# Scores in two parts with larger tiles, and small matmuls interleaved with projections, in a gated linear attention step

### What does this kernel compute?

```python
def step(Smat, inp):
    qt, kt, vt, gt = inp
    Smat = Smat * jnp.exp(gt)[..., None] + kt[..., None] * vt[..., None, :]
    o = jnp.einsum('...k,...kv->...v', qt, Smat)
    return (Smat, o)
...
q = jnp.einsum('mbtd,dk->mbtk', tx, w_q).reshape(NUM_MEM, b, cap, NUM_HEADS, HDK) * scale
k = jnp.einsum('mbtd,mdk->mbtk', tx, w_k).reshape(NUM_MEM, b, cap, NUM_HEADS, HDK)
v = jnp.einsum('mbtd,mdk->mbtk', tx, w_v).reshape(NUM_MEM, b, cap, NUM_HEADS, HDV)
...
o_mem = jnp.moveaxis(_gla(to_t(q), to_t(k), to_t(v), to_t(gk)), 0, 2)
o_rout = _reconstruct(o_mem, trunc, sorted_idx, rw, mask, b, s0)
```

### What was edited?

Scores are computed in two parts of 256 tokens, and decayed queries are made in two parts as well. In a chunk, the late 32 queries meet all 64 keys in one matmul (weights 32 x 64, 32 columns moving) and the early 32 queries meet the early 32 keys in another (weights 32 x 32, 32 columns moving); before, the early keys met all 64 queries (64 columns moving) and the late keys the late 32 queries. Heads are now the innermost loop. In the loop step the updates move behind the first half of the next group's values, in front of the gate; the second half of the values stands between the two parts of the scores. Outputs take the masked scores' part first and the states' part second. The indirect transfers wait for other events of the step.

```diff
@@ scatter_slot (gather_slot is changed in the same way)
-                pool.wait_ge(d_u, s)
+                pool.wait_ge(d_o, s)
                 scatter(b, 0, 3)
-                pool.wait_ge(d_o, s)
-                scatter(b, 3, 6)
-                pool.wait_ge(d_q, s + 1)
-                scatter(b, 6, 8)
+                pool.wait_ge(d_s, 2 * s + 1)
+                scatter(b, 3, 5)
+                pool.wait_ge(d_s, 2 * s + 2)
+                scatter(b, 5, 7)
+                pool.wait_ge(d_u, s + 1)
+                scatter(b, 7, 8)
@@ ScalarE's loop
             softplus(0)
             decays(0)
+            values(0, 0)
             for s in range(NG):
...
-                values(s, 0)
...
                 if routed(s + 2):
                     rows_in(s + 2, 1)
+                if s + 1 < NG:
+                    values(s + 1, 0)
@@ VectorE
             def masked(g):
-                dve.wait_ge(d_s, g + 1)
+                dve.wait_ge(d_s, 2 * g + 2)
...
-                nc.vector.scalar_tensor_tensor(qd[:, :], bank[6], float(HDK) ** -0.5, eq[:, :],
-                                               ALU.mult, ALU.mult).then_inc(d_qd, 1)
+                for part in range(2):
+                    t = slice(CAP * part, CAP * part + CAP)
+                    nc.vector.scalar_tensor_tensor(qd[:, t], bank[6][:, t], float(HDK) ** -0.5, eq[:, t],
+                                                   ALU.mult, ALU.mult).then_inc(d_qd, 1)
@@ TensorE
-            def scores(g):
-                pe.wait_ge(d_qd, g + 1)
...
-                for j, h, c, lo in product(range(TB), range(NH), range(2), range(2)):
-                    lo = lo * CH // 2
-                    s = slice(P * j + CH * c + lo, P * j + CH * c + lo + CH // 2)
-                    t = slice(P * j + CH * c + lo, P * j + CH * c + CH)
-                    to = slice(CH * c + lo, CH * c + lo + CH // 2)
-                    r = slice(HDK * h, HDK * h + HDK)
-                    ins = mm(bank[h][to, CH * j + lo:CH * j + CH], kd[r, s], qd[r, t])
+            def scores(g, part):
+                pe.wait_ge(d_qd, 2 * g + part + 1)
...
+                early, late = slice(0, CH // 2), slice(CH // 2, CH)
+                for j, c in product((2 * part, 2 * part + 1), range(2)):
+                    at = lambda a: slice(P * j + CH * c + a.start, P * j + CH * c + a.stop)
+                    to = lambda a: slice(CH * j + a.start, CH * j + a.stop)
+                    both = slice(0, CH)
+                    for h in range(NH):
+                        r = slice(HDK * h, HDK * h + HDK)
+                        mm(bank[h][CH * c:CH * c + CH, to(late)], kd[r, at(both)], qd[r, at(late)])
+                    for h in range(NH):
+                        r = slice(HDK * h, HDK * h + HDK)
+                        ins = mm(bank[h][CH * c:CH * c + CH // 2, to(early)], kd[r, at(early)], qd[r, at(early)])
                 ins.then_inc(d_s, 1)
@@
             def outputs(g):
+                pe.wait_ge(d_am, g + 1)
+                for j in range(TB):
+                    for i in range(2):
+                        for c, h in ((0, i), (1, 3 - i), (1, 1 - i), (0, 2 + i)):
+                            s = slice(CH * c, CH * c + CH)
+                            mm(bank[h][half(c, h), HDV * j:HDV * j + HDV], am[s, h, j, :],
+                               vv[s, g % 2, j, HDV * h:HDV * h + HDV], j == 0, True)
                 pe.wait_ge(d_t, g + 1)
-                pe.wait_ge(d_am, g + 1)
...
                         for h in range(NH):
                             r = slice(HDK * h, HDK * h + HDK)
-                            mm(bank[h][half(c, h), HDV * j:HDV * j + HDV], qd[r, t], tst[r, n, :],
-                               (c, h) not in opened, False)
-                            opened.add((c, h))
-                for j in range(TB):
-                    for i in range(2):
-                        for c, h in ((0, i), (1, 3 - i), (1, 1 - i), (0, 2 + i)):
-                            s = slice(CH * c, CH * c + CH)
-                            ins = mm(bank[h][half(c, h), HDV * j:HDV * j + HDV], am[s, h, j, :],
-                                     vv[s, g % 2, j, HDV * h:HDV * h + HDV], False, True)
+                            ins = mm(bank[h][half(c, h), HDV * j:HDV * j + HDV], qd[r, t], tst[r, n, :], False, True)
                 ins.then_inc(d_o, 1)
@@ TensorE's loop
             gate(0)
+            values(0, 0)
             for s in range(NG):
-                values(s, 0)
+                if s >= 1:
+                    updates(s - 1)
                 if s + 1 < NG:
                     gate(s + 1)
                 if s >= 1:
                     outputs(s - 1)
-                if s < NG:
-                    keys(s)
-                    queries(s)
+                keys(s)
+                queries(s)
...
-                if s < NG:
-                    keys_t(s)
-                    values(s, 1)
-                    if s == 1:
-                        counts()
-                    if routed(s + 2):
-                        rows_t(s + 2, 0)
-                    scores(s)
-                    if routed(s + 2):
-                        rows_t(s + 2, 1)
-                    updates(s)
+                keys_t(s)
+                scores(s, 0)
+                values(s, 1)
+                if routed(s + 2):
+                    rows_t(s + 2, 0)
+                scores(s, 1)
+                if s == 1:
+                    counts()
+                if s + 1 < NG:
+                    values(s + 1, 0)
+                if routed(s + 2):
+                    rows_t(s + 2, 1)
+            updates(NG - 1)
             outputs(NG - 1)
```

More of the change, by code:

```diff
@@ L431, in gather_slot @@
                 if b < LAST:
-                    pool.wait_ge(d_u, s)
+                    pool.wait_ge(d_o, s)
                     gather_back(b, 0, 3)
[L434 to L437, removed]
+                    pool.wait_ge(d_s, 2 * s + 1)
+                    gather_back(b, 3, 5)
+                    pool.wait_ge(d_s, 2 * s + 2)
+                    gather_back(b, 5, 7)
+                    pool.wait_ge(d_u, s + 1)
+                    gather_back(b, 7, 8)
                 else:
@@ L728, in decays @@
                 if g >= 1:
-                    act.wait_ge(d_qd, g)
+                    act.wait_ge(d_qd, 2 * g)
                 for half_, at in ((lo, dec), (hi, cum)):
@@ L1080, in decayed_keys @@
                 if g >= 1:
-                    dve.wait_ge(d_s, g)
+                    dve.wait_ge(d_s, 2 * g)
                 nc.vector.tensor_tensor(kd[:, :], bank[5], ek[:, :], ALU.mult).then_inc(d_kd, 1)
@@ L1578, in keys_t @@
                 ins.then_inc(d_kp, 1)
-            def scores(g):
-                pe.wait_ge(d_qd, g + 1)
[L1582 to L1592, removed]
-                for j, h, c, lo in product(range(TB), range(NH), range(2), range(2)):
-                    lo = lo * CH // 2
-                    s = slice(P * j + CH * c + lo, P * j + CH * c + lo + CH // 2)
-                    t = slice(P * j + CH * c + lo, P * j + CH * c + CH)
-                    to = slice(CH * c + lo, CH * c + lo + CH // 2)
-                    r = slice(HDK * h, HDK * h + HDK)
-                    ins = mm(bank[h][to, CH * j + lo:CH * j + CH], kd[r, s], qd[r, t])
+            def scores(g, part):
+                pe.wait_ge(d_qd, 2 * g + part + 1)
+                if part == 0:
+                    if g >= 1:
+                        pe.wait_ge(d_ob, g)
+                    turn, out_, route, logit = (step_of(g, f) for f in (12, 13, 15, 16))
+                    if turn is not None:
+                        pe.wait_ge(f_ont, 2 * turn + 2)
+                    if out_ is not None:
+                        pe.wait_ge(f_x1, 2 * out_ + 2)
+                    if route is not None:
+                        pe.wait_ge(f_xt2, 2 * route + 2)
+                    if logit is not None:
+                        pe.wait_ge(f_l8, logit + 1)
+                early, late = slice(0, CH // 2), slice(CH // 2, CH)
[9 more added lines that the diff above has]
+                        ins = mm(bank[h][CH * c:CH * c + CH // 2, to(early)], kd[r, at(early)], qd[r, at(early)])
@@ L1603, in updates @@
                 pe.wait_ge(d_kt, g + 1)
-                pe.wait_ge(d_qd, g + 1)
+                pe.wait_ge(d_qd, 2 * g + 2)
                 pe.wait_ge(d_vs, 2 * g + 2)
@@ L1618, in outputs @@
             def outputs(g):
+                pe.wait_ge(d_am, g + 1)
[5 more added lines that the diff above has]
+                               vv[s, g % 2, j, HDV * h:HDV * h + HDV], j == 0, True)
                 pe.wait_ge(d_t, g + 1)
-                pe.wait_ge(d_am, g + 1)
                 heads = [lo // CH for _, lo, _ in pieces(g)]
-                opened = set()
                 for j in range(TB):
```

### Where does the old version spend its time?

The page is one execution under the profiler, slowest core; times in us unless marked ns, Lnnn a source line. Parts: engine busy times, 40 slices in busy tenths (PEclk is TensorE's granted clock), DMA queues, the critical chain, the costliest instruction groups (busy, mean ns, idle before and its releaser), DMA issues.

```text
span 856.9 us, 22577 instructions
## 1 busy us (share of the span) xinstructions
PE 724.6 (85%) x9727; PEld 550.3 (64%) x9727; DVE 392.3 (46%) x1132; ACT 308.8 (36%) x629; POOL 236.7 (28%) x232
## 2 busy tenths in 40 slices
PE   3998898999999999999999867203499999999994
PEld 3875665677777888778887655202347666766683
DVE  7517853553556667666675635698001001100111
ACT  2655433534354456465555324000141231123100
POOL 5300054454445130312213120000624332211222
PEclk9999988999998999999999976555599999999998
DMA  7940133233343443534344313700452454231212
GB/s 245 401 124 2 52 107 110 100 133 120 125 142 126 130 150 123 176 118 133 99 153 145 116 38 122 228 0 0 139 185 50 129 142 123 30 99 19 26 20 29
DMA packets 75435, 96.58 MB, mean 113 GB/s; under 512 B 11322, under 2 KB 67042, under 8 KB 74187
## 3 DMA queue, kind: packets, MB, share of 16 engines
q1 hardware_dynamic: 62506, 69.78, 24.8%
q0 software_dynamic: 12288, 25.12, 11.9%
q10 hardware_dynamic: 544, 0.27, 0.1%
HBM read 53.78 MB, written 41.55 MB: 111 GB/s over the span
## 4 chain that ended last, share of the span: by engine, by line
PE 80%; DVE 10%; issue 5%; ACT 3%; another core or an unknown queue 1%; DMA 1%; POOL 0%; DVEq 0%; POOLq 0%; ACTq 0%
PE bank L1522 49%; PE attn L1522 20%; PE bank L1480 4%; PE bank L1570 2%; DVE arena L1338 2%; PE bank L1577 1%; PE attn L1835 1%; PE attn L1469 1%; DVE gs L1402 1%; DVE gs L1397 1%; PE attn L1662 1%; DMA arena<-in_L_attn_x_dram 1%; PE attn L1686 1%; DVE st L909 0%
## 5 line engine op out<-in xcount | busy, mean ns | idle before, releaser
L1522 PE MATMUL bank<-xT,arena 128*128 128x256 f32 (+1 forms) x480 | 136.0, 431 | 0.7 <-ACT lg L641 0.7
L1522 PE MATMUL bank<-arena,xT 128*128 128x256 f32 (+1 forms) x448 | 131.3, 439 | 1.5 <-issue 1.5
L407 POOL DMA_INDIRECT big<-o_m,gidx x64 | 67.7, 1057 | 185.4 <-PE bank L1522 136.0
L1522 PE MATMUL attn<-arena 32*32 32x32 f32 (+3 forms) x5824 | 95.9, 221 | 21.6 <-issue 17.2
L1522 PEld LDWEIGHTS attn<-arena 32*32 32x32 f32 (+2 forms) x5824 | 79.7, 119 | 46.4 <-issue 36.3
L1522 PEld LDWEIGHTS bank<-xT,arena 128*128 128x128 f32 x480 | 90.6, 193 | 29.4 <-issue 17.8
L1449 DVE TENSOR_TENSOR arena<-bank,b2b 128x256 f32<-128x256 f32 x32 | 13.6, 425 | 203.2 <-PE bank L1522 203.2
L1522 PEld LDWEIGHTS bank<-arena,xT 128*128 128x128 f32 x448 | 87.1, 203 | 29.7 <-issue 18.4
L400 POOL DMA_INDIRECT x_c<-big,sidx x64 | 69.0, 1078 | 134.0 <-PE bank L1522 95.8
L479 POOL DMA_INDIRECT out_dram<-arena,idxs x32 | 49.7, 1553 | 131.2 <-DVE arena L1456 100.4
L466 POOL DMA_INDIRECT arena<-x_p,idxs x32 | 32.3, 1009 | 135.1 <-DVE idxs L1411 98.8
(11 more groups left out here) (240 smaller groups left out, 1063.0 us busy)
## 6 DMA issues: line engine op xcount, KB each, us to landing
x_c<-zeros SPq DMA_DIRECT2D x8, 1024.0 KB, 12.8
xT<-x_c SPq DMA_DIRECT2D x16, 512.0 KB
o_m<-arena SPq DMA_DIRECT2D x16, 512.0 KB
xT<-in_L_ffn_W_dram SPq DMA_DIRECT2D x8, 1024.0 KB, 9.5
gs<-in_L_ffn_W_dram SPq DMA_DIRECT2D x8, 1024.0 KB, 7.6
arena<-in_L_attn_x_dram SPq DMA_DIRECT2D x8, 512.0 KB, 7.6
xT<-in_L_attn_x_dram SPq DMA_DIRECT2D x8, 512.0 KB
out_dram<-xT SPq DMA_DIRECT2D x8, 512.0 KB, 5.2
```

The costliest lines, as they stand in the source:

```text
L407: nc.gpsimd.indirect_dma_start(og[:, b % 2, k, j, :], None, o_m[b], bass.IndirectOffsetOnAxis(gidx[:, k, t:t + 1], 0), bounds_check=MROWS ...
L1522: return nc.tensor.matmul(out_, l, r, start=a, stop=z, skip_group_check=True)
```

### How long did it take before?

| | |
|---|---|
| time, median of 3 | 857.42 us (851.1 to 862.19) |
| time of the profiled execution | 858.87 us |
| its span | 856.9 us |
| TensorE matmul busy | 724.6 us, 85% of the span |
| TensorE weight load busy | 550.3 us, 64% |
| VectorE busy | 392.3 us, 46% |
| ScalarE busy | 308.8 us, 36% |
| GpSimd busy | 236.7 us, 28% |
| TensorE busy from 200 to 440 us | 226.9 of 240 us |

### Faster or slower?

The kernel now needs 10.4% more time.

The changed kernel takes 948.38 us (median of 10 runs, 945.99 to 949.82) where the kernel before took 858.87 us in the same comparison (10 runs, 851.1 to 863.25). The ratio is 1.1036, 95% interval 1.1003 to 1.1068: 10% slower, some 90 us. The profiled execution has a span of 944.3 us.

A forecast was written before the change was run, and what follows sets the result against it. TensorE, hardly ever resting in the attention stage (about 80 to 500 us), was taken to set the pace by its work and the gaps before small matmuls; 11 + 2 + 7 - 4 = 16 us, 857 becomes 841, range 826 to 857.

The forecast's parts named there:

- The scores by moving columns: Attention-stage scores: time goes by columns moved, so 128 matmuls take about 1.15 us, not 1.46, in 24 steps: 7 us back.
- The way to slower that was named: Scores go by weight loads, half now 64 wide: +0.65 us in 24 steps, gaps only move, about 876 us; slower 0.06.
- Gaps between small matmuls: Attention stage: cutting the longest run, scores with updates, into three returns about 11 of 18.9 us of TensorE idle.
- Masked values first in the outputs: Outputs: putting the masked values first covers perhaps 2 of the 4.0 us TensorE waits for states from VectorE.
- The new waits: First scores meet unfinished queries, next values wait for ScalarE's copy: an estimated 0.15 us a step, 4 us lost.
- The indirect transfers have slack before their readers: Indirect transfers move by a few microseconds and have slack before their readers, so nothing was counted for them.

The follow-up runs named there:

- run 48: Not a label: 48 counts update instructions. The run: changed kernel with old score loop, both score parts behind the values and updates back at their old place, 887.96 us.

### Why was the prediction wrong?

The forecast was 841 us, 2% faster; the kernel takes 948.38 where the kernel before takes 858.87, 10% slower. The main cause is one thing that the forecast didn't see: the new scores take turns between two shapes of weight tiles, and TensorE loses its overlap at each turn. The changed kernel with its score matmuls merely reordered, so that a step has 4 groups of one shape instead of 16, took 892.07 us: 56 of the 90 us come from the order of the same matmuls, 37 of them in the scores themselves and 16 in the values behind them, at a lower granted clock (0.92 in the attention stage, 0.97 when reordered). With the old score loop in the changed kernel it was 890.43, and with the new loop alone in the kernel before 911.01, against 860.63 in that comparison.

- **The scores by moving columns (7 us back): wrong, and the step that decided.** The forecast divided times of runs of one shape by their columns, 11 ns for 48 and 16 for 64, and concluded that with 32 columns the 128 instructions of a step take 1.15 us (in proportion it would be 0.97; the forecast shows no working for 1.15). They take 3.66 us, two halves of 1.83. Those rows could not show what a change of shape costs, since each run in them had one shape of weights, and between the two rows not only the columns differ but the weights as well (32 x 32 and 64 x 32). A group of 8 instructions of one shape takes 1.83 / 8 = 0.229 us, about as long as a single one of these matmuls from start to end (238 and 209 ns on average for the two shapes in the profile after): two groups hardly overlap at all. The Trainium skill has a rule that fits, in "TensorEngine Tiling (Array Packing)", Tiling Modes, Key Properties: "Changing tiling mode (not just tile) drains the TensorE". The trace agrees with it, and the reordered run shows that 32 x 64 and 32 x 32 weights count as two modes.
- **What fewer columns gain by themselves stays open.** With the shapes grouped a half of a step's scores took 0.86 us, with the old loop and half again as many columns 0.84. But a turn of about 0.15 us is left in each half of the reordered run. Without it a half would take about 0.7 us, an estimate, and a step some 0.3 us less than with the old loop, which is what the forecast had. No run had the new matmuls without a turn.
- **The way to slower that was named, scores going by their weight loads (876 us): right in direction, wrong in mechanism.** The reordered run has the same wide loads and takes 0.86 us a half.
- **Gaps between small matmuls (11 us back, of 18.9 idle in front of scores and updates), because the longest run is cut in three: not by that.** Between the first and last key transposes issue gaps were 23.1 us before, 8.0 after, and 17.1 with the old score loop in the changed kernel. With the indirect transfers put back at their old events as well, and the runs cut just the same, they were 33.1, more than before. So the cut alone gave nothing back; the gaps went with the events of the transfers. Why the changed kernel has still fewer than 17.1 was not tested.
- **Masked values first in the outputs (2 us back, of 4.0): as forecast.** The outputs' wait for the states fell from 4.0 to 1.6 us. This part of the change was not tested alone.
- **The new waits (4 us): too small by far.** Of the two that the forecast named, unfinished queries cost 2.8 us with the old score loop (3.2 in the changed kernel), and values hardly wait for ScalarE's copy (0.2). Two others were not named: with the old score loop TensorE waits 12.0 us in front of scores for the residual (the sum of a layer's input and the attention's output, which VectorE makes late in the step), and 8.6 us for decayed keys, 0.6 before; the three together are some 23 us. Idle time in the stage goes from 27.5 to 45.7 us, and busy time is 9 us longer, which together is the stage's 27 us. For the first, scores lost the values and transposes that stood between them and the residual; with both parts put behind the values again the wait fell to 0.2 us and the time from 890.43 to 879.7. For the second the cause is not shown. Updates right ahead of the gate can keep VectorE chaining states when the gate ends, so that the gate's eviction starts late: in one step of the changed kernel the gate ends at 353.32 us and the states at 353.79, and the eviction begins at 353.70, where before it began 0.04 us after the gate. But with the updates back at their old place the wait was still 6.6 us, and with the updates ahead of the gate and the transfers at their old events it was 1.4.
- **"The indirect transfers have slack before their readers", and count nothing: wrong.** The last gather of a batch now waits for the updates of the next step, and VectorE waits 11.5 us in the seven batches where it waited for none. It matters more which matmuls the transfers run beside: with the old score loop the new order takes 890.43 us with the new events and 927.4 with the old ones, and with scores and updates back at their old places, so nearly the old order, the new events take 887.96, where the kernel before takes 863.13 in the same comparison. Runs of small matmuls break off while indirect transfers are under way, so each order needs the events that keep the two apart. Within the change the moved events were worth 37 us.

What stays open is a clean split of the last 20 us, those of the new order with scores behind the values: the one run on it, with the updates put back as well, exchanged a part of the wait for decayed keys for broken updates.

### What carries over to other kernels?

Keep small matmuls of one tile shape together: before widening some tiles of a run, count how often the shape changes (about 0.16 us each time here), and put all matmuls of one shape before those of the other if their outputs are independent. A time per instruction read from runs of one shape says nothing of a mix. When work is moved inside a full step, look at each wait that the moved work used to hide, and at which runs of small instructions the indirect transfers then fall on; move the transfers' events with the work.

### What did the runs show of the hardware?

- A change between 32 x 64 and 32 x 32 weights ends the overlap of small float32 matmuls: a half of the scores has 8 groups when shapes alternate and 2 when grouped, and takes 1.83 against 0.86 us, so a change costs about (1.83 - 0.86) / 6 = 0.16 us. In single starts, the first instruction of the next shape begins 0.12 or 0.15 us after the last one of the shape before it, where inside a group of 8 starts are 0.01 us apart but for one distance of 0.03 or 0.06.
- Runs of small matmuls break into pieces, some of 4 or 5 instructions, with gaps of 0.37 to 0.49 us, while GpSimd's indirect transfers are under way: in one run 48 update instructions broke into three pieces, in another 64 score instructions as well, and the next updates and scores, without transfers, ran through. Moving the transfers' events alone changed these gaps from 17.1 to 33.1 us in the stage. What the two share was not measured, and not every gap has a transfer beside it: in the kernel before, 9 of 34 gaps inside such runs (of those over 0.15 us), 0.45 to 1.9 us long, have none that was issued in the 4 us before them.
- The granted clock was lower where such gaps were: from 160 to 240 us it was 1.00 of 2.4 GHz with the transfers kept off the small runs and 0.87 with them among the small runs, and behind a wait of 3.27 us eight matmuls took 3.78 us instead of 1.99, nearly the ratio of the two levels, 1.2 and 2.4 GHz. But it was also lower with scores of alternating shape and hardly a gap: with the new score loop alone in the kernel before, TensorE was idle 9.8 us in the stage, 27.5 before, and the clock was 0.90, 0.96 before. With the same matmuls of the changed kernel grouped by shape it rose from 0.92 to 0.97.
